# Two transformer layers on one core: the waits at the seam of the layers, and the order of two feed-forward tiles in the first rounds of the second layer

### What does this kernel compute?

```python
x = x + attention(ln(x) @ w_qkv) @ w_ao                       # layer 0
x = x + attention(ln(x) @ w_q, enc @ w_kv) @ w_co             # gives x2
x = x + gelu(ln(x) @ w1 + b1) @ w2 + b2                       # gives x3; w1: 512 x 2048

xa = ln(x); sx = shifted(xa) - xa                             # layer 1
z = xa + sx * maa_x
xxx = tanh(z @ maa_w1).reshape(b, l, 5, 32) @ maa_w2
xk, xw, xv, xr, xg = xa + sx * (maa_stack + xxx)
w = exp(-exp(time_decay + tanh(xw @ td_w1) @ td_w2))
r, k, v, g = xr @ Wr.T, xk @ Wk.T, xv @ Wv.T, silu(xg @ Wg.T)
for t: a = k_t v_t; out_t = r_t (u a + s); s = a + w_t s      # 32 heads of 16 x 16
x1 = x + group_norm(out) * g @ Wo.T
xc = ln(x1); sx2 = shifted(xc) - xc                           # channel part
out = x1 + sigmoid(xr2 @ Wfr.T) * (square(relu(xk2 @ Wfk.T)) @ Wfv.T)
```

### What was edited?

The first block ends without waiting for the store of x3 (batch 0) and for the two weight quarters in flight. The waits are put where the second block uses them: TensorE waits for the ring at its first use of each quarter, GpSimd waits for the store before it overwrites `xf`, SyncE before it reads x3 of batch 0 back.

In rounds without channel part (d absent) and with a feed-forward part, which are the first and second round, `ff1(t, f, 3)` and its GELU move from behind k to ahead of z's product. In the second of them `ff2(t, f, 0)` moves as well, from behind `add_rows(s, 5)` to ahead of `add_rows(s, 4)` and k.

```diff
@@ attention_block, end of SyncE's program
             sp.wait_ge(x_out.sem, x_out.at(BATCH - 1, 1))
-            sp.wait_ge(x3_out.sem, x3_out.at(0, 1))
-            for i in range(2):
-                sp.wait_ge(ring_in[i].sem, ring_in[i].at(1, 1))
@@ attention_block, end
+        return ring_in, x3_out
@@ recurrent_block, SyncE, ahead of the load of xr
                     sp.wait_ge(out_out.sem, out_out.at(s, 0))
                     alone(sp)
+                    if s == 0:
+                        sp.wait_ge(early_x3_out.sem, early_x3_out.at(0, 1))
+                        alone(sp)
                     sp.wait_ge(x3_out.sem, x3_out.at(s, 1))
@@ recurrent_block, GpSimd, ahead of xf
                         alone(pool)
+                        if a == 0:
+                            pool.wait_ge(early_x3_out.sem, early_x3_out.at(0, 1))
+                            alone(pool)
                         pool.wait_ge(x3_out.sem, x3_out.at(a, 1))
@@ recurrent_block, TensorE, ff_weights
                 n = FF_STEPS.index((layer, quarter))
+                if f == 1 and n < 2:
+                    pe.wait_ge(early_ring_in[n].sem, early_ring_in[n].at(1, 1))
                 pe.wait_ge(ring_in[n % 2].sem, ring_in[n % 2].at(f, n // 2 + 1))
@@ recurrent_block, TensorE, body
                 if f is not None and d is None:
                     ff1(t, f, 2)
+                    ff1(t, f, 3)
                 if s is not None:
                     add_rows(s, 2)
...
                     ff1(t, f, 1)
+                if f is not None and d is None and s is not None:
+                    ff2(t, f, 0)
                 if s is not None:
                     add_rows(s, 4)
...
-                if f is not None:
+                if f is not None and d is not None:
                     ff1(t, f, 3)
                 if s is not None:
                     add_rows(s, 5)
-                if f is not None:
+                if f is not None and (d is not None or s is None):
                     ff2(t, f, 0)
@@ recurrent_block, ScalarE, body
                 if f is not None and d is None:
                     gelu(f, 2)
+                    gelu(f, 3)
...
-                if f is not None:
+                if f is not None and d is not None:
                     gelu(f, 3)
```

More of the change, by code:

```diff
@@ L1208, in vectors_b, with recurrent_block @@
                    "ffn_maa_k", "ffn_maa_r", "ln3_s", "ln3_b"] + [f"stack{f}" for f in range(MIX)]
-def recurrent_block(nc, sems, T, keep, x2_dram, x3_dram, out_dram):
+def recurrent_block(nc, sems, T, keep, x2_dram, x3_dram, out_dram, early_ring_in, early_x3_out):
     with ExitStack() as ctx:
@@ L2602, in two_layers @@
         keep = kept_tensors(nc, sems, T)
-        attention_block(nc, sems, T, keep, x2_dram, x3_dram)
-        recurrent_block(nc, sems, T, keep, x2_dram, x3_dram, out_dram)
+        early_ring_in, early_x3_out = attention_block(nc, sems, T, keep, x2_dram, x3_dram)
+        recurrent_block(nc, sems, T, keep, x2_dram, x3_dram, out_dram, early_ring_in, early_x3_out)
 _INPUTS = {"x": "x", "enc": "ctx_2048", "mask_self": "mask_1x1xSxS2_fc1", "mask_cross": "mask_Bx1xSxS2_ff1",
```

### Where does the old version spend its time?

How to read it: one execution, slowest core, us unless ns; L and a number is a source line. 1 busy time by engine, 2 the same in 40 slices (tenths; PEclk the granted TensorE clock), 3 DMA queues, 4 the chain that set the end, 5 groups by cost and what they waited for, 6 DMA issues and landing times.

```text
span 2068.2 us, 29343 instructions
## 1 busy us (share of the span) xinstructions
PE 1898.3 (92%) x11284; PEld 1299.0 (63%) x11284; DVE 1444.1 (70%) x2469; ACT 870.6 (42%) x2068; POOL 494.6 (24%) x238
## 2 busy tenths in 40 slices
PE   5789999999999999798799999999999999997667
PEld 4566666666666665465676666766766767656433
DVE  3466767676666635127978978888889789787972
ACT  3466666766657646121243243242332432321222
POOL 2233333434333322011221211212202212112100
PEclk9899999999999999999899999999999999998879
DMA  7000000100001021533564453654654645624330
GB/s 215 26 1 26 12 26 11 37 26 11 27 11 67 11 87 62 200 134 127 165 208 155 160 200 132 194 194 149 191 182 166 201 153 163 204 82 146 110 101 32
DMA packets 152787, 227.80 MB, mean 110 GB/s; under 512 B 24184, under 2 KB 72056, under 8 KB 152648
## 3 DMA queue, kind: packets, MB, share of 16 engines
q1 hardware_dynamic: 127272, 205.07, 30.1%
q10 hardware_dynamic: 25376, 20.86, 3.2%
HBM read 183.94 MB, written 41.96 MB: 109 GB/s over the span
## 4 chain that ended last, share of the span: by engine, by line
PE 42%; DVE 7%; issue 3%; DMA 2%; ACT 2%; POOL 2%; ACTq 1%; DVEq 0%; POOLq 0%; SPq 0%
PE b_f_bank L1779 9%; PE b_f_bank L1769 8%; PE b_a_bank L1802 7%; PE b_c_bank L1812 7%; DVE b_ring L2096 3%; PE b_c_bank L1802 3%; PE b_y_bank L1871 2%; PE b_a_bank L1835 2%; DVE b_ring L2085 1%; DMA b_o<-b_o_all 1%; POOL b_mixed L1691 1%; DMA b_o_all<-b_osum 1%; PE b_f_bank L1886 1%; PE b_c_bank L1821 1%; PE b_a_bank L1856 1%
## 5 line engine op out<-in xcount | busy, mean ns | idle before, releaser
L409 POOL TENSOR_TENSOR a_prob<-a_prob,a_rowinv 128x1024 f32<-128x1024 f32 x128 | 242.2, 1893 | 505.6 <-DVE a_rowinv L864 505.5
L1096 ACT ACTIVATE a_prob<-a_score,a_low 128x256 f32<-128x256 f32 x512 | 253.6, 497 | 226.8 <-DVE a_low L856 226.8
L2096 DVE TENSOR_TENSOR_SCAN b_ring<-b_ws,b_ring 128x1028 f32<-128x1028 f32 x128 | 318.3, 2528 | 3.0
L1769 PE MATMUL b_f_bank<-k_hT_early,k_w_early 128*128 128x256 f32 x896 | 210.6, 390 | 3.8 <-DVE k_enc_early L2200 2.5
L1779 PE MATMUL b_f_bank<-k_w_early 128*128 128x512 f32 x448 | 200.2, 597 | 0.0
L856 DVE CUSTOM_DVE_ANT_0 a_score<-a_score,a_fill 128x256 f32<-128x256 f32 x512 | 196.7, 448 | 4.8 <-DVE a_score L843 0.2
L1769 PEld LDWEIGHTS b_f_bank<-k_hT_early,k_w_early 128*128 128x128 f32 x896 | 170.4, 194 | 41.2 <-issue 18.8
L1691 POOL TENSOR_TENSOR b_mixed<-b_mixed,b_xaT 128x1024 f32<-128x1024 f32 x40 | 118.2, 2971 | 323.6 <-DVE b_mixed L2122 283.3
L2085 DVE TENSOR_TENSOR b_ring<-b_ks,b_vs 128x2048 f32<-128x2048 f32 x64 | 179.9, 2811 | 11.4 <-issue 11.4
L843 DVE SCALAR_TENSOR_TENSOR a_score<-a_S,a_mask 128x1024 f32<-128x1024 f32 x128 | 150.8, 1220 | 48.7 <-PE a_S L603 48.7
L836 DVE TENSOR_SCALAR a_ctxT<-a_O,a_vec 128x256 f32<-128x256 f32 x64 | 31.0, 484 | 209.8 <-PE a_O L633 209.8
(11 more groups left out here) (198 smaller groups left out, 3011.1 us busy)
## 6 DMA issues: line engine op xcount, KB each, us to landing
k_w_early<-in_w_dram SPq DMA_DIRECT2D x64, 1024.0 KB, 5.5
b_vs<-b_v_all SPq DMA_DIRECT2D x32, 512.0 KB, 4.5
b_shared<-in_Wv_dram SPq DMA_DIRECT2D x8, 1024.0 KB, 6.4
b_shared<-in_Wk_dram SPq DMA_DIRECT2D x8, 1024.0 KB, 5.3
b_shared<-in_Wo_dram SPq DMA_DIRECT2D x8, 1024.0 KB, 6.2
b_shared<-in_Wfk_dram SPq DMA_DIRECT2D x8, 1024.0 KB, 7.9
b_shared<-in_Wfv_dram SPq DMA_DIRECT2D x8, 1024.0 KB, 5.3
b_w_all<-b_wT ACTq DMA_DIRECT2D x8, 514.0 KB, 4.6
```

Source lines behind the costliest of these rows:

```text
L409: nc.gpsimd.tensor_tensor(two, two, inv.to_broadcast([P, 2 * TT, SEQ]), ALU.mult)\
L1096: last = nc.scalar.activation(prob[:, slot, a * SEQ:(a + 1) * SEQ], score[:, j, a * SEQ:(a + 1) * SEQ], ACT.Exp, bias=low[:, head, a:a + 1 ...
L1769: last = nc.tensor.matmul(bank[:, m * SEQ:(m + 1) * SEQ], w1[:, cg, col_:col_ + P], hTf[:, cg, :], start=(cg == 0), stop=(cg == CG - 1))
L2096: last = nc.vector.tensor_tensor_scan(x_, flat(ws[:, :, :]), x_, 0.0, ALU.mult, ALU.add)
```

### How fast was the old version?

| | |
|---|---|
| time, median of 3 runs | 2073.63 us (2073.55 to 2074.72) |
| profiled execution: own time / span | 2069.96 us / 2068.2 us |
| TensorE (PE) busy | 1898.3 us (92%) |
| VectorE (DVE) busy | 1444.1 us (70%) |
| ScalarE (ACT) busy | 870.6 us (42%) |
| GpSimd (POOL) busy | 494.6 us (24%) |
| mean granted TensorE clock | 0.965 of full speed |

### What happened to the run time?

The kernel now needs 0.53% less time.

The changed kernel took 2062.07 us (median of 4 runs, 2061.17 to 2064.21) against 2074.18 us beside it: ratio 0.9947, 95% interval 0.9931 to 0.9963, or 12.1 us less. Two later comparisons on other occasions gave 0.9959 (0.9944 to 0.9974; 2064.23 against 2071.94 us) and 0.9960 (0.9948 to 0.9972; 2063.05 against 2072.3 us), 7.7 and 9.3 us less. The prediction was 2067.5 us, 6.1 us less, with 2063.5 as its low end.

A forecast was written before the change was run, and what follows sets the result against it. SyncE's store wait was taken to hold every engine at the seam, with TensorE setting the path after the second round's gap. Sum -6.3 - 2.6 + 2.8 = -6.1 us gave 2067.5 us, range 2063.5 to 2070.5.

The forecast's parts named there:

- the seam term: Between the two layers: SyncE's 6.3 us wait for the store of x3 goes and all of layer two starts earlier, -6.3 us.
- First round: Second layer: a 3.7 us feed-forward tile fills TensorE's 2.55 us hole; z's product starts about 1.1 us later, net -2.6 us.
- The guess that it would be spared its slow clock: First round, second layer: denser work could spare k its slow product (9.6 us), a further 2 us; part of the low end.
- Second round: Second layer: moving two 3.7 us tiles from a VectorE-bound stretch saves nothing; TensorE idles some 8 us, clock dip costs +2.8 us.
- The other side: Second block's start: loads collide with store and quarter, first products wait several us, dip doubles; gain gone, about 2075 us.

### Why was the prediction wrong?

The direction was right and the gain was given too small: 6.1 us forecast, 12.1 us in the first timing, 7.7 and 9.3 us in two later ones. From the last add of the first layer to the second round's td2 product the traces hold 194.2 and 192.7 us before, and 185.8, 183.9 and 183.9 us after: 8.9 us less in the mean. (td2's product is the second one of the decay, `td_w2`; it stands at the end of the part of the second round that the change touches.)

**Main cause of the gain: the waits at the seam.** With only the waits at the end of the first block taken out (for the store of x3 and the two weight quarters) and every tile in its old place the kernel took 2063.84 us against 2071.94, ratio 0.9958, which is all that the whole change has (0.9959 beside it). Two things lie in it. The wait for the store of x3 is 6.3 us, the time between the last add of the first block and the first operation of the second falling from 7.9 to 1.64 us. The rest is the clock: behind 8.4 us of idling TensorE's first two feed-forward tiles took 9.3 to 10.0 us at a granted clock of 0.76 and 0.71, behind 2.1 us they took 7.1 us at 1.00 in six traces of seven.

**The step that failed** is the seam term: -6.3 us in the sum, where the traces show 6.2 to 6.3 us and 2 to 3 us more. The prediction took the wait as SyncE's row gave it and shifted all that follows as it stood. It left out that the same 8 us of idling had slowed the products behind it. It did use this mechanism, but only for the gap that the change makes, not for the one that it removes. The missing part is 2.2 to 2.9 us in six traces of seven without the wait and 0.5 to 1.2 us in the seventh, where the tiles took 8.83 us. With the waits kept and 7.0 us of products that nobody reads ahead of the barrier, the first tiles took 7.15 us too, at a granted clock of 1.00, and with 14.0 us of them 7.14: idling is the cause, not the loads in flight. The time of the kernel with 7.0 us of them, ratio 0.9991 (0.9980 to 1.0002), is too close to 1 to price the part by itself. With the missing part the sum would have been 8 to 9 us less, near 2065 us. This fits the two later timings; the first, 2062.07 us, lies about 3 us further, and that rest has its own paragraph below.

The trace agrees with the Trainium skill, page "TensorE: Matmul & The Clock Gate", section "Part 1: The HAM clock gate (the "warmup" mystery)", which states that the low clock is the default and activity releases it. That section also states that the number of slow matmuls at a kernel's start differs from run to run; here, behind a gap inside a kernel, it differs too, with 8.83 us in one trace and 7.14 in six behind the same idle times.

**First round, held.** A feed-forward tile in the hole ahead of z's product was priced at -2.6 us. With the seam and this tile the stretch from xa's transpose to v's product is 42.2 us, with the seam alone 45.2: -3.0 us. The hole swallowed 2.7 us of the 3.7, and z's product starts 1.0 us later. The rest comes from k's product, 0.4 us shorter. The guess that it would be spared its slow clock did not come true: behind 3.4 us of idling it takes 9.2 to 9.3 us in the changed kernel and 9.6 to 9.7 in the kernel before, at a granted clock of 0.77 and 0.74.

**Second round, held.** Two tiles taken from ahead of a wait for VectorE were said to save nothing and to cost 2.8 us by the clock. VectorE's mix that releases TensorE starts 34.1 us behind z's product with and without them, TensorE idles 7.5 us ahead of the product that waits for it instead of 1.3, and from z's to td2's product it is 43.0 us instead of 39.8: +3.2 us. Without these two moves the kernel took 2059.88 us against 2064.23 with them. With the moves kept and 7.1 us of products that nobody reads in the gap it took 2059.12 us against 2063.05, and the stretch was 39.8 us again.

**The other side did not come.** Loads that collide with the store and the quarter in flight, and so hold the first products for several us, were to cost the gain. TensorE idles 0.97 us ahead of its first feed-forward tile, where it was 0.86, and the store's wait, now on GpSimd, lets it begin 0.4 us later than before, counted from the block's first operation.

So the reordering nets to nothing (-3.0 and +3.2 us; 2063.84 us without it, 2064.23 with it), and the seam is the gain: -6.3 us and 2 to 3 us more.

**The rest of the first timing.** 12.1 us is 3 us more than the traces hold, though their 8.9 us lie inside its interval (7.7 to 14.3 us). The kernel before took 2065.0 to 2075.1 us in 18 runs beside one comparison, and the three runs that the prediction had (2073.55 to 2074.72) did not show that spread; the range was too narrow for it. Traces show differences of this size in parts that the change leaves alone: in three traces of the changed kernel the first layer ends at 848.2 to 851.0 us, and in two traces of the kernel before the part behind the second round's td2 product lasts 1025.6 and 1028.4 us. In that last part the final Wo product takes 8.5 or 10.1 us behind the same idle time of 3.52 us. What sets which of the two a run gets was not tried, and of the eight runs of the first timing one alone has a trace (2064.21 us, the slowest of the changed kernel's four), so where the 3 us lay stays open.

### What carries over to other kernels?

A wait ahead of a barrier of all engines holds every engine, so put it where the data are used. When it goes, count also what the idling did to the clock of TensorE behind it: here 2 to 3 us on top of 6.3. Moving work out of a stretch that another engine bounds saves nothing and can cost, since the gap that it leaves may be long enough for the clock to fall; a tile belongs in a hole that already exists. Read a gain of half a per cent from stretches between the same operations in several traces, not from one pair of spans: here one pair gave 5.7 us and one timing 12.1 for what the stretches give as 8.9.

### What did the hardware show that was not expected?

- Products that nobody reads, put into a gap that TensorE would idle through, pay if they fit it: 7.1 us of them in a gap of 7.5 us gave 3.2 us back; 14.0 us in the same gap cost more than they gave. Leaving the two tiles where they stood gave the same without added work (ratio 0.9938, against 0.9942 with it).
- Short idle times already count. Behind 2.50 us of waiting a feed-forward tile (x16) took 5.38 us, in the kernel before as in the changed one, where it takes 3.62 us otherwise; in the lines below, of the changed kernel, the granted clock is 0.72 from 950 to 956 us and 1.00 from 944 to 948. The length of the gap alone does not decide it: behind 2.55 us z's product took 2.00 us in the kernel before, for 1.89 without a gap.

```profile
944.58 3.62 PE L1776 MATMUL b_f_bank<-k_hT_early,k_w_early 128*128 128x256 f32 x16
950.69 5.38 PE L1776 MATMUL b_f_bank<-k_hT_early,k_w_early 128*128 128x256 f32 x16 [2.50 <-DVE k_enc_early L2210]
```

- Each fp32 product stands as two records in the trace: 16 products of 512 columns gave x32 in 14.0 us, and a feed-forward tile of 8 products gives x16 (so it is 8 products, not the 16 that the text ahead of the prediction has). Reading a row's count as the number of products doubled the added work of two experiments.
